# Gathered rows written straight into the attention's tile, in turns of 128 calls

**Profile.** The page is one execution under the profiler, slowest core; times in us unless marked ns, Lnnn a source line. Parts: engine busy times, 40 slices in busy tenths (PEclk is TensorE's granted clock), DMA queues, the critical chain, the costliest instruction groups (busy, mean ns, idle before and its releaser), DMA issues. The chain is left out here.

```text
span 22154.6 us, 223587 instructions
## 1 busy us (share of the span) xinstructions
PE 7580.9 (34%) x79070; PEld 3367.3 (15%) x79070; DVE 7858.2 (35%) x10937; ACT 3653.6 (16%) x6239; POOL 10287.3 (46%) x10259
## 2 busy tenths in 40 slices
PE   0377601000000000696888888883000000000059
PEld 0122200000000000242333333331000000000024
DVE  9866496001001002444555555551100100110244
ACT  0122200000000000237333333361000000000023
POOL 0011387777777777421000000015777777777720
PEclk8688755555555555898677767796555555555579
DMA  0000201111111111352000000141111111111135
GB/s 38 20 30 30 85 4 43 38 38 44 38 38 44 38 38 34 96 137 72 29 29 29 29 28 30 33 162 56 38 38 38 44 38 38 44 38 38 34 88 130
DMA packets 787086, 1073.76 MB, mean 48 GB/s; under 512 B 287476, under 2 KB 503636, under 8 KB 765652
## 3 DMA queue, kind: packets, MB, share of 16 engines
q1 hardware_dynamic: 405844, 612.28, 9.4%
q0 software_dynamic: 343104, 219.83, 5.6%
q10 hardware_dynamic: 37440, 230.74, 2.9%
HBM read 671.93 MB, written 390.08 MB: 48 GB/s over the span
## 5 line engine op out<-in xcount | busy, mean ns | idle before, releaser
L894 POOL DMA_INDIRECT g_got<-table,g_ring x8192 | 8283.4, 1011 | 2496.6 <-issue 2496.6
L1118 PE MATMUL g_rowsP<-g_eye,g_meta 128*20 128x128 f32 x12 | 2.9, 416 | 10767.4 <-DVEq L1162 10767.4
L1010 DVE TENSOR_TENSOR g_z<-g_gs,g_pr 128x512 f32<-128x512 f32 x64 | 44.3, 692 | 8727.3 <-DMA g_gs<-rows 8727.3
L2030 POOL DMA_DIRECT2D m_x<-x x64 | 34.3, 537 | 3884.5 <-POOLq L1539 3878.1
L980 ACT ACTIVATE g_out<-g_u 128x512 f32<-128x512 f32 x64 | 40.3, 630 | 10749.4 <-DVE g_d L1025 10749.4
L1118 PEld LDWEIGHTS g_rowsP<-g_eye,g_meta 128*20 128x20 f32 x12 | 1.5, 142 | 10768.0 <-DVEq L1162 10767.6
L1359 PE MATMUL f_hP<-f_xn,f_w 128*128 128x512 f32 x2048 | 965.6, 594 | 698.9 <-DMA f_xn<-xn 698.9
L1366 PE MATMUL f_oP<-f_hid,f_w 128*128 128x512 f32 x2048 | 962.1, 592 | 0.0
L1388 ACT ACTIVATE f_hid<-f_hP,f_b 128x512 f32<-128x512 f32 x1024 | 648.4, 684 | 1120.2 <-PE f_hP L1359 1120.2
L962 POOL DMA_INDIRECT ad<-g_nodes,k_start_row x512 | 695.6, 1359 | 182.4 <-issue 155.4
L526 POOL DMA_INDIRECT cb_got<-dst,k_blki x256 | 248.7, 972 | 1135.2 <-DVE cb_le L537 1072.2
(11 more groups left out here) (402 smaller groups left out, 16059.0 us busy)
## 6 DMA issues: line engine op xcount, KB each, us to landing
g_got<-table,g_ring POOLq DMA_INDIRECT x8192
f_gate<-gates SPq DMA_DIRECT2D x128, 1024.0 KB
rows<-g_got SPq DMA_DIRECT2D x512, 192.0 KB, 1.9
g_gs<-rows ACTq DMA_DIRECT2D x64, 1536.0 KB, 6.2
state<-g_out ACTq DMA_DIRECT2D x64, 1536.0 KB, 6.0
h_x<-x SPq DMA_DIRECT2D x128, 256.0 KB
xn<-h_xn POOLq DMA_DIRECT2D x128, 256.0 KB, 2.5
f_xn<-xn SPq DMA_DIRECT2D x128, 256.0 KB, 3.0
```

What stands on the lines that cost most here:

```text
L894: pool.indirect_dma_start(self.got[:,par,k,:],None,self.table,bass.IndirectOffsetOnAxis(ap=self.ring[:,par,k:k+1].bitcast(u32),axis=0)).th ...
```

**Timings so far.**

| | us |
|---|---|
| median of three runs | 22172.03 (22157.79 to 22200.94) |
| the profiled execution, its own time | 22156.14 |
| its span | 22154.6 |
| GpSimd (POOL) busy | 10287.3, 46% of the span |
| of that the gather calls (L894), x8192 | 8283.4, 1011 ns each, 2496.6 idle before them |
| VectorE (DVE) busy | 7858.2, 35% |
| TensorE (PE) busy | 7580.9, 34% |

**Reference program.**

```python
h = (x_flat @ W_gat).reshape(M, HEADS, NUM_EXPERTS)
src = jnp.concatenate([edge_index[0], loops])
dst = jnp.concatenate([edge_index[1], loops])
a_src = (h * att_src).sum(-1)
a_dst = (h * att_dst).sum(-1)
e = jax.nn.leaky_relu(a_src[src] + a_dst[dst], negative_slope=0.2)
e_max = jax.ops.segment_max(e, dst, num_segments=M)
ee = jnp.exp(e - e_max[dst])
denom = jax.ops.segment_sum(ee, dst, num_segments=M)
alpha = ee / (denom[dst] + 1e-16)
msg = h[src] * alpha[:, :, None]
agg = jax.ops.segment_sum(msg, dst, num_segments=M).reshape(M, HEADS * NUM_EXPERTS) + b_gat
scores = _layernorm(agg, ln_gamma, ln_beta).reshape(M, HEADS, NUM_EXPERTS).mean(1)
```

**Change tried.** The ring `got`, its stores and the DRAM tensor `rows` are gone. Each call writes its row into `gs[:,par,k,:]`, the tile that VectorE reads; a turn is 128 calls, and its indices are loaded 128 columns at a time. Ahead of a turn GpSimd waits for the indices and, with `used.before(pool,i,2)`, where `used` is the flag `spread`, until VectorE has read the tile that the buffer held before; VectorE waits for the gather's own semaphores in place of the load's. The flags of VectorE, `spread` among them, are still started after `order.vector(dve)`.

```diff
--- before.py
+++ after.py
@@ -848,7 +848,6 @@
 COLS=E//P
 HI=256
 HW=24
-GHALF=16
 C=128
 NF=20
 FAR=1e30
@@ -857,48 +856,34 @@
 class Gather:
 
 
-    def __init__(self, nc, room, src, table, rows):
-        self.nc,self.table,self.rows,self.src=nc,table,rows,src
-        self.ring=room.sb("ring",[P,2,GHALF],i32)
-        self.got=room.sb("got",[P,2,GHALF,HW])
-        self.ring_in,self.stored=room.pair("ring_in"),room.pair("stored")
-        self.gathered=Rows(room,"gathered",GHALF)
+    def __init__(self, nc, room, src, table, rows, used):
+        self.nc,self.table,self.src,self.rows,self.used=nc,table,src,rows,used
+        self.ring=room.sb("ring",[P,2,C],i32)
+        self.ring_in=room.pair("ring_in")
+        self.gathered=Rows(room,"gathered",C)
         self.gate=room.sem("gather_gate")
-    def load(self,sp,i,par):
-        sp.dma_start(self.ring[:,par,:],self.src[:,bass.ds(i*GHALF,GHALF)]).then_inc(self.ring_in[par],16)
-    def store(self,sp,t,par):
-        i=t*2+par
-
-        self.gathered.wait(sp,t+1,par)
-        sp.dma_start(self.rows[:,bass.ds(i*GHALF,GHALF),:],self.got[:,par,:,:]).then_inc(self.stored[par],16)
     def sync(self,sp):
-        self.load(sp,0,0)
-        self.load(sp,1,1)
-        with sp.Fori(0,COLS//(2*GHALF)-1) as t:
+        def load(i,par): sp.dma_start(self.ring[:,par,:],self.src[:,bass.ds(i*C,C)]).then_inc(self.ring_in[par],16)
+        for par in range(2): load(par,par)
+        with sp.Fori(0,COLS//(2*C)-1) as t:
             for par in range(2):
-                self.store(sp,t,par)
-                self.load(sp,t*2+par+2,par)
-        for par in range(2): self.store(sp,COLS//(2*GHALF)-1,par)
-        for par in range(2): sp.wait_ge(self.stored[par],8*COLS//GHALF)
-    def tile_stored(self,eng,i):
-
-        for s in self.stored: eng.wait_ge(s,(i+1)*(8*C//GHALF))
-    def fetch(self,pool,i,par,first):
-        pool.wait_ge(self.ring_in[par],(i-par)*8+16)
-        pool.sem_inc(self.gate,1)
-        if not first:
-
-            pool.wait_ge(self.stored[par],(i-par)*8)
-            pool.sem_inc(self.gate,1)
-        for k in range(GHALF):
-            pool.indirect_dma_start(self.got[:,par,k,:],None,self.table,bass.IndirectOffsetOnAxis(ap=self.ring[:,par,k:k+1].bitcast(u32),axis=0)).then_inc(self.gathered.of(k,par),16)
+                self.landed(sp,t*2+par,par)
+                load(t*2+par+2,par)
+    def landed(self,eng,i,par):
+
+        for s in self.gathered.sems[par]: eng.wait_ge(s,(i-par)*(4*C)+8*C)
     def pool(self,pool):
-        self.fetch(pool,0,0,True)
-        self.fetch(pool,1,1,True)
-        with pool.Fori(1,COLS//(2*GHALF)) as t:
-            for par in range(2): self.fetch(pool,t*2+par,par,False)
-
-def attention(nc, keep, src, dst, ad, table, rows_d, state_d, bgat, gamma, beta, eye, gates, beside=None, tag="g"):
+        with pool.Fori(0,COLS//(2*C)) as t:
+            for par in range(2):
+                i=t*2+par
+                pool.wait_ge(self.ring_in[par],t*16+16)
+                pool.sem_inc(self.gate,1)
+                self.used.before(pool,i,2)
+                pool.sem_inc(self.gate,1)
+                for k in range(C):
+                    pool.indirect_dma_start(self.rows[:,par,k,:],None,self.table,bass.IndirectOffsetOnAxis(ap=self.ring[:,par,k:k+1].bitcast(u32),axis=0)).then_inc(self.gathered.of(k,par),16)
+
+def attention(nc, keep, src, dst, ad, table, state_d, bgat, gamma, beta, eye, gates, beside=None, tag="g"):
 
 
 
@@ -914,7 +899,6 @@
             ctx.enter_context(nc.cleanup_on_exit())
             r=Room(nc,ctx,tag+"1")
             order=beside(Room(nc,ctx,tag+"s")) if beside else None
-            g=Gather(nc,r,src,table,rows_d)
             rowfirst=r.sb("rowfirst",[P,HW])
             gs=r.sb("gs",[P,2,C,HW])
             ed=r.sb("ed",[P,2,C,4])
@@ -933,10 +917,10 @@
             first_in=r.sem("first_in")
             d_in=r.pair("d_in")
             e_in=r.pair("e_in")
-            g_in=r.pair("g_in")
             out_in=r.pair("out_in")
             began=r.sem("began")
             same,broken,known,shaped,leaky,topped,fallen,shifted,weighed,spread,summed=r.flags("same broken known shaped leaky topped fallen shifted weighed spread summed")
+            g=Gather(nc,r,src,table,gs,spread)
             N=COLS//C
             dstc=dst.rearrange("(p b) w -> p (b w)",p=P)
             edr=ad[0:E,:].rearrange("(p c) f -> p c f",p=P)
@@ -974,8 +958,6 @@
                         spread.before(act,i,2)
                         nc.scalar.dma_start(ds[:,par,:],dstc[:,bass.ds(i*C-1,C+1)]).then_inc(d_in[par],16)
                     nc.scalar.dma_start(ed[:,par,:,:],edr[:,bass.ds(i*C,C),:]).then_inc(e_in[par],16)
-                    g.tile_stored(act,i)
-                    nc.scalar.dma_start(gs[:,par,:,:],rows_d[:,bass.ds(i*C,C),:]).then_inc(g_in[par],16)
                     shifted.of(act,i)
                     nc.scalar.activation(out[:,par,1:C+1,16:20],u[:,:,:],ACT.Exp)
                     nc.scalar.activation(dd[:,:,:],d[:,:,:],ACT.Exp).then_inc(weighed.sem,1)
@@ -1006,7 +988,7 @@
                         ins=V.tensor_tensor_scan(pr[:,par,:,h],cont[:,:],ed[:,par,:,h],0.0 if begin else pr[:,1-par,C-1,h:h+1],ALU.mult,ALU.add)
                     ins.then_inc(known.sem,1)
                     known.of(dve,i)
-                    landed(dve,g_in,i,par)
+                    g.landed(dve,i,par)
                     V.tensor_tensor(z[:,:,:],gs[:,par,:,16:20],pr[:,par,:,:],ALU.add).then_inc(shaped.sem,1)
                     shaped.of(dve,i)
                     V.scalar_tensor_tensor(z[:,:,:],z[:,:,:],0.2,z[:,:,:],ALU.mult,ALU.max).then_inc(leaky.sem,1)
@@ -2065,12 +2047,12 @@
     src=[dram(f"src{l}",[P,COLS],i32) for l in range(2)]
     dst=[dram(f"dst{l}",[NBLK,BLK]) for l in range(2)]
     ad=[dram(f"ad{l}",[E+NODES,4]) for l in range(2)]
-    rows,state=dram("rows",[P,COLS,HW]),dram("state",[E,HW])
+    state=dram("state",[E,HW])
     x1,x2,x3=dram("x1",[P,NODES]),dram("x2",[P,NODES]),dram("x3",[P,NODES])
     xn,table,gates=dram("xn",[P,NODES]),dram("table",[NODES,HW]),dram("gates",[EX,NODES])
     def project(l,x): heads(nc,x,a[f"wg{l}"],a[f"att{l}"],a["c_ones"],xn,table,tag=f"h{l}")
     def attend(l,beside=None):
-        attention(nc,keep[l],src[l],dst[l],ad[l],table,rows,state,a[f"bgat{l}"],a[f"gamma{l}"],a[f"beta{l}"],a["c_eye"],gates,beside,tag=f"g{l}")
+        attention(nc,keep[l],src[l],dst[l],ad[l],table,state,a[f"bgat{l}"],a[f"gamma{l}"],a[f"beta{l}"],a["c_eye"],gates,beside,tag=f"g{l}")
     def feed(l,x,x_out,beside=None):
         experts(nc,x,xn,gates,a[f"w1_{l}"],a[f"b1_{l}"],a[f"w2_{l}"],a[f"b2_{l}"],x_out,beside,tag=f"f{l}")
     def bounds(l): return lambda room: Bounds(nc,room,dst[l],keep[l])
```

**Forecast.** GpSimd's gather calls, issued one after another, were taken to bound both attention layers. From 22172 us, plus 322 us for the late start in layer 0, minus 15 us for the detours, came 22479 us; predicted 22480 us, range 22440 to 22560.

**Outcome.** Slower: a run takes 1.8% more time than it did.

The changed kernel takes 22583.48 us (median of 8 runs, 22533.01 to 22602.9), the kernel before on the same chips 22175.37 us: a ratio of 1.0179, 95% interval 1.0164 to 1.0194. It is 408 us slower (364 to 430 us by that interval), where 307 us (322 - 15) had been forecast, and it lies 23 us above the end of the range.

What follows compares the result with a forecast made beforehand.

Steps and rivals of the forecast that it cites:

- The bound: Both attention layers: GpSimd's gather calls, 0.94 us plus 0.30 us each, set the pace; VectorE waits 140 us per tile.
- The main cause: Layer 0's first two turns wait for `spread`, started after VectorE's sort; 258 calls come later, adding 322 us.
- The saved detour: End of each attention layer: the last store and load back go away, about 8 us, 15 us for both layers.
- the calls cost what they cost before: Gather calls in both layers: the change leaves their number and cost alone, 1.30 us per call over a long stretch.
- The long loop body: Gather loop body of 256 calls: each jump back may cost something; no size given, it only widens the range.
- The rival: Layer 0: flag up before the sort ends, GpSimd not held, only detours go: 22157 us, no change (within 0.2%: 0.04).

**Why the prediction had the cause right and the size wrong.**

**The bound: right.** The prediction said that GpSimd, issuing one gather call after another, bounds both attention layers. After the change VectorE still waits about 140 us per tile for it (142.55 us for the last of the first layer), and what GpSimd lost came out in the time.

**The main cause: right, and measured both ways.** Of the 408 us, about 323 us come from this: GpSimd's first turn now waits for the flag `spread`, which tells that VectorE has read a tile's buffer and which VectorE starts only after its sort of the other layer's edges. The trace of the changed kernel shows that wait as one piece of 430.7 us ahead of the first gather call, ended by VectorE's queue. With the flag started ahead of the sort and nothing else changed, the changed kernel fell from 1.0179 to 1.0043 times the kernel before, 302 us. With only that wait put into the kernel before, it rose to 1.014 times, 310 us. The prediction had counted the 258 calls that used to be issued during the sort at 1.25 us each, 322 us. The two measured steps, 302 and 310 us, are known to about 50 us and 38 us, and 322 us lies within both. The traces are sharper. From the first to the last gather call of the first layer it was 5443.5 us before, 5336.9 us with that wait alone, and 5387.4 us after the change, 51 us of which are the gaps told below. So 431 us of waiting cost 323 to 324 us. Counting calls, not the length of the wait, was the right way: beside the sort 104 of the 258 calls took over 1.5 us, most of them 1.9 to 2.0, in place of 0.94. A sum with the whole 431 us would have come within 10 us of the measured time, but by luck: the kernel before with the wait alone rose by 310 us, and its interval ends at 348 us.

**The saved detour: right.** The prediction gave 8 us per layer for the last turn's store to DRAM and the load back into the tile, and nothing for all the others. From the start of the last call to VectorE's use of the tile it took 10.37 us before and 2.45 us after, 7.9 us less. With the early flag, and turns of 16 calls straight into the tile, the kernel took 0.9989 times the kernel before [0.9979, 0.9998], about 24 us less (4 to 47 us), where two detours are 16 us. The changed kernel moves 872.39 MB in place of 1073.76 MB, and the 201 MB that are gone gave no more than that.

**The step that failed: the calls cost what they cost before.** The prediction said that the change leaves the number and the cost of the calls alone, and kept at most a cost of the loop's jump back for the range. In fact each turn of 128 calls has one gap of about 1.9 us where 0.30 us is usual, after its 113th call: 64 gaps, 102 us. This term, set at 0, is the miss: 322 + 102 - 16 = 408 us. That 408 us were measured to the microsecond is luck, as the interval reaches from 364 to 430 us. Two things bear out the size. With the flag started early the kernel took 1.0043 times the kernel before with its turns of 128, and 0.9989 times with turns of 16 and with turns of 64, which have no gap: 0.0054, or 120 us with 43 us to each side. And in the second layer, which has no sort beside it, from the first gather call to the first call of the part behind took 5369.1 us before and 5415.1 us after, 46 us more, where 51 us of gaps less the detour are 43.

**The long loop body: no cost.** The kernel before with its loop written out to 256 calls, turns of 16 kept, took 1.0003 times as long [0.9992, 1.0014] and had no gap. The Trainium skill, "Runtime: NRT & Kernel Launch", section "Instruction fetch mechanics", says that most engines hold 32 KiB of instructions, 512 of them, and that a taken branch costs a fetch where its target is out of that window. The loop after has 265 instructions by its source and the loop of that run about 320, both within 512; the run agrees with the page, as the jump back left no gap.

**What makes the gap is open.** It is not the length of the loop's code (above). It is not a lack of waits: a wait that was long met, put after every 16 calls, left all 64 in place (1.0186 times the kernel before), and so did waits for the landing of the calls 17 to 32 back (1.003 with the flag early), and so did SyncE loading indices every 16 calls (1.0034). It is not the tile as the target alone: with turns of 16 or 64 into the same tile there was none. It is not the index ring of 128 columns alone, which without gaps stood in the kernel before at 0.9997. Nor is it the number of calls without a wait between them: behind the tiles of each layer GpSimd gathers 256 rows per partition from `state`, the first 128 of them with no wait at all, and no call there had more than 0.4 us of idle time before it (in us: total, times, longest):

```profile
POOL g_tot L1095 <- issue: 78.1, 256, 0.4
```

In the gather loop the gap came with turns of 128 calls into the tile and their index ring of 128 columns together; which part of them makes it was not found. It is no property of this loop alone either, as the kernel before has it elsewhere. There GpSimd looks up block rows in turns of 4 calls, in code without a loop, 256 calls for each of the two layers, and in both the trace has such a gap after 113 and after 225 of them. The first of the four:

```profile
1613.95 0.94 POOL L526 DMA_INDIRECT cb_got<-dst,k_blki  x1 [8.16 <-DVE cb_le L537]
1617.16 0.95 POOL L526 DMA_INDIRECT cb_got<-dst,k_blki  x1 [2.26 <-issue]
```

**The rival.** The prediction's other case was that the flag is up before the sort ends, so that only the detours go, for 22157 us. It did not come about: the first gather call came 0.6 us after VectorE had reached the attention, so GpSimd was held to the end.

**What to carry to other kernels.**

When a ring is taken away and the producer writes straight into the consumer's tile, it inherits the consumer's "buffer is free" flag. Look when that flag is first raised: here the first two buffers were free from the start, but the consumer said so only after 430 us of other work. Price such a late start by the work that the producer had done in that time, not by its length, and start the flag of an empty buffer before anything else; transfers that already ran beside the bottleneck give nothing back when they go, but for the last one.

**What the runs showed of the hardware beyond what was expected.**

- A row of indirect calls on GpSimd, 1.25 us each, can have a gap of 1.9 us (2.26 us in the block lookup) after exactly 113 calls. It repeated in each of the 64 turns of 128, in all four variants that kept such turns (in three of them with 0.9 to 1.0 us in the first turn, beside the sort), and in no gather loop with turns of 16 or 64.
- An indirect call of 0.94 us took 5.95 us where it fell beside VectorE's 20 scans of a tile, once in 30 of the 32 tiles of each layer, before and after the change. The last tile's scans have no gather call beside them. The first tile's scans, which start from zero where the others start from a column of the tile before, slowed no call beyond 1.25 us. The timeline of the kernel before, with the last 15 of the 20 scans of one tile in its first row:

```profile
5003.76 6.79 DVE L1031 TENSOR_TENSOR_SCAN g_out<-g_dd,g_out 128x128 f32<-128x128 f32 x15
5004.08 1.03 POOL L894 DMA_INDIRECT g_got<-table,g_ring  x1 [0.30 <-issue]
5005.42 5.95 POOL L894 DMA_INDIRECT g_got<-table,g_ring  x1 [0.30 <-issue]
5011.67 0.94 POOL L894 DMA_INDIRECT g_got<-table,g_ring  x1 [0.30 <-issue]
```

It ends at 5011.37, when the scans are over (5010.55). The Trainium skill, "SBUF — State Buffer", warns in its note on "The 'DVE blocks DMA' trap" that GpSimd can't write the descriptors of its own DMAs while VectorE runs an instruction in a two-port mode and so holds the port pair that they share. The slow call looks like that, but no run here shows in which mode the scans ran, and none took them away.
